# Attention scores from two float32r parts in two row halves of TensorE, with maxima over two banks and P·V by query half

## The edit

Q and K are split into two float32r parts instead of three bfloat16 ones, so a head's stack has 48 rows (three products of parts), 50 with the maxima. Two heads stand side by side in the stack, one from row 0 and one from row 64, and a matmul uses 64 rows. For the maxima two heads' matmuls fill two banks, and one VectorE reduction reads both. Scores are ordered by query half, then key tile, then head. ScalarE takes two neighbouring banks in one exponential where the rotation of three banks allows it, else one. P·V is summed for one query half at a time in one bank, which is copied out twice per group. The step that made the middle part on ScalarE and one of the two subtractions on VectorE are gone from each projected unit; the threshold of the ternary weights is computed after the last unit instead of before the fourteenth.

```diff
-        parts = [sb(sq_, f"parts{i}", [P, 3, L], BF16) for i in range(2)]
-        resid = [sb(sq_, f"resid{i}", [P, L]) for i in range(2)]
+        parts = [sb(sq_, f"parts{i}", [P, 2, L], F32R) for i in range(2)]
...
-            qst[i], kst[i] = sb(at, f"qst{i}", [P, GH, L], BF16), sb(at, f"kst{i}", [P, GH, L], BF16)
+            qst[i], kst[i] = sb(at, f"qst{i}", [P, GH // 2, L], F32R), sb(at, f"kst{i}", [P, GH // 2, L], F32R)
...
-        probs = [sb(pst, f"probs{i}", [P, L]) for i in range(2 * GH)]
+        probs = sb(pst, "probs", [P, NPT, HALF])
...
-        Q_PART, K_PART = (0, 0, 1, 0, 2, 1), (0, 1, 0, 2, 0, 1)
-        SR = 6 * DK
+        Q_PART, K_PART = (0, 0, 1), (0, 1, 0)
+        SR = 3 * DK
+        RT = P // 2
...
+        MP = GH * KT
...
-        score_bank = lambda c, e: (c + e) % 3
-        max_bank = lambda c, m: (3, 6, 7)[(c + m) % 3]
-        turn_bank = lambda c: max_bank(c + 1, 2)
+        def pair_of_maxima(m):
+
+            return m // 4, m // 2 % 2, m % 2
+
+        score_bank = lambda c, e: 4 + (c + e) % 3
+        max_banks = lambda m: slice(2 * (m % 2), 2 * (m % 2) + 2)
+        turn_bank = 2
+        pv_bank = 7
+        slot = lambda c, e: (4 * c + e) % NPT
+
+        def exponentials(c):
+
+            e, tiles = 0, GH * 2 * KT
+            while e < tiles:
+                width = 2 if (c + e) % 3 == (0, 1, 0)[c % 3] and e + 1 < tiles else 1
+                yield e, width
+                e += width
...
-                for e in range(2 * GH * KT):
...
+                for e, width in exponentials(c):
+                    at_least(act, score_done, i, 192, 64 * c + e + width)
+                    if e % GH == 0 or (e + width - 1) % GH == 0:
+                        at_least(act, pv_done, i, 48, 16 * c + (e + width - 1) // GH - NPT // GH + 1)
+                    if width == 2:
+                        nc.scalar.activation(probs[:, slot(c, e):slot(c, e) + 2, :], psum[:, score_bank(c, e):score_bank(c, e) + 2, :], ACT.Exp, scale=DK ** -0.5).then_inc(exp_done, 2)
...
-                at_least(dve, mx_done, i, 192, 64 * c + m + 1)
-                nc.vector.tensor_reduce(mx[c % 2][:, j, qt, a:a + 1], psum[:, max_bank(c, m), :], AX.X, ALU.max).then_inc(mx_read, 2)
+                qt, p, a = pair_of_maxima(m)
+                at_least(dve, mx_done, i, 3 * MP, MP * c + m + 1)
+                nc.vector.tensor_reduce(mx[c % 2][:, 2 * p:2 * p + 2, qt, a], psum[:, max_banks(m), :], AX.X, ALU.max).then_inc(mx_read, 1)
...
-                at_least(pe, mx_read, i, 2 * 192, 2 * (64 * c + m - 2))
-                mm(psum[:, max_bank(c, m), :], qst[c % 3][0:SR, j, P * qt:P * qt + P], kst[c % 3][0:SR, j, a * HALF:a * HALF + HALF], start=True, stop=True).then_inc(mx_done, 1)
+                at_least(pe, mx_read, i, 3 * MP, MP * c + m - 1)
+                for r in range(2):
+                    k = slice(RT * r, RT * r + SR)
+                    last = mm(psum[:, max_banks(m), :][:, r, :], qst[c % 3][k, p, P * qt:P * qt + P], kst[c % 3][k, p, a * HALF:a * HALF + HALF], start=True, stop=True)
+                last.then_inc(mx_done, 1)
...
-                n, a = e // 2, e % 2
-                kt, j = n // GH, n % GH
+                h, j = e // GH, e % GH
+                a, kt, p, k = h // KT, h % KT, j // 2, slice(RT * (j % 2), RT * (j % 2) + SR + 2)
                 at_least(pe, exp_done, i, 192, 64 * c + e - 2)
-                mm(psum[:, score_bank(c, e), :], kst[c % 3][0:SR + 2, j, P * kt:P * kt + P], qst[c % 3][0:SR + 2, j, a * HALF:a * HALF + HALF], start=True, stop=True).then_inc(score_done, 1)
+                mm(psum[:, score_bank(c, e), :], kst[c % 3][k, p, P * kt:P * kt + P], qst[c % 3][k, p, a * HALF:a * HALF + HALF], start=True, stop=True).then_inc(score_done, 1)
...
                 for h in range(2 * KT):
-                    kt, a = h // 2, h % 2
                     ahead_by = 1 if h < KT else 2
-                    for k in range(4):
+                    for k in range(2):
                         if g + ahead_by < NGRP:
-                            maximum(i, c + ahead_by, 4 * ((h + KT) % (2 * KT)) + k)
-                        scores(i, c, 4 * h + k)
+                            maximum(i, c + ahead_by, 2 * ((h + KT) % (2 * KT)) + k)
+                        for e in range(GH * h + 2 * k, GH * h + 2 * k + 2):
+                            if g == 0 and e == 2:
+                                pe.wait_ge(lo_ready, NU)
+                            scores(i, c, e)
...
-                    if kt > 0:
-                        gather(i, c, kt - 1, a)
+                    if h > 0:
+                        gather(i, c, h - 1)
                     elif g > 0:
-                        gather(i, c - 1, KT - 1, a)
+                        gather(i, c - 1, 2 * KT - 1)
```

More of the change, by code:

```diff
@@ L28 @@
 KT = L // P
+NPT = 12
 HID = 2048
@@ L231, in build @@
         st_x2 = sem("st_x2")
-        ld_qkv, hi_ready, r1_ready, mid_ready, lo_ready, qk_done = (sem(n) for n in ("ld_qkv", "hi_ready", "r1_ready", "mid_ready", "lo_ready", "qk_done"))
+        ld_qkv, hi_ready, lo_ready, qk_done = (sem(n) for n in ("ld_qkv", "hi_ready", "lo_ready", "qk_done"))
         xh_ready, xl_ready, wh_ready, wl_ready = (sem(n) for n in ("xh_ready", "xl_ready", "wh_ready", "wl_ready"))
@@ L260, in build @@
         f_added, out_ready = sem("f_added"), sem("out_ready")
-        Q_PART, K_PART = (0, 0, 1, 0, 2, 1), (0, 1, 0, 2, 0, 1)
-        SR = 6 * DK
+        Q_PART, K_PART = (0, 0, 1), (0, 1, 0)
+        SR = 3 * DK
+        RT = P // 2
         UNITS = [(b, w, c) for b in range(B) for c in range(KC) for w in range(2)]
         NU = len(UNITS)
-        first_maxima = [(0, m) for m in range(64)] + ["reduce", (1, 0), (1, 1), "turn"] + [(1, m) for m in range(2, 32)]
+        MP = GH * KT
+        first_maxima = [(0, m) for m in range(MP)] + ["reduce", (1, 0), "turn"] + [(1, m) for m in range(1, MP // 2)]
         def first_maxima_after(kind, n):
             if kind == "v":
-                at, count = 4 * (n - 5), 4
+                at = 2 * (n - 5)
             else:
-                at, count = 4 * (NT - 5) + 4 * (n - 2), 4
-            return first_maxima[at:at + count] if n >= (5 if kind == "v" else 2) else []
-        score_bank = lambda c, e: (c + e) % 3
-        max_bank = lambda c, m: (3, 6, 7)[(c + m) % 3]
-        turn_bank = lambda c: max_bank(c + 1, 2)
-        qk_banks = lambda u: slice(0, 2) if u % 2 == 0 else slice(4, 6)
-        v_bank = lambda t: (2, 5)[t % 2]
+                at = 2 * (NT - 5) + 2 * (n - 2)
+            return first_maxima[at:at + 2] if n >= (5 if kind == "v" else 2) else []
+        def pair_of_maxima(m):
[11 more added lines that the diff above has]
+                e += width
+        qk_banks = lambda u: slice(6, 8) if (u == 0 or (u > 1 and u % 2 == 1)) else slice(4, 6)
+        v_bank = lambda t: 6 + t % 2
         x3_bank = lambda t: t % 4 if t >= NT - 4 else 4 + t % 4
@@ L358, in load_stack, with rows @@
             def load_stack(i, c, which=(0, 1)):
-                rows = lambda w, n: qk_dram[w, n].rearrange("(g j d) t -> g d j t", j=GH, d=DK)[i * 3 + c] if isinstance(i, int) else \
-                    qk_dram[w, n].rearrange("(g j d) t -> g d j t", j=GH, d=DK)[bass.ds(i * 3 + c, 1)].rearrange("o d j t -> (o d) j t")
+                def rows(w, n, r):
+                    heads = qk_dram[w, n].rearrange("(g p r d) t -> r g d p t", p=GH // 2, r=2, d=DK)[r]
+                    return heads[i * 3 + c] if isinstance(i, int) else heads[bass.ds(i * 3 + c, 1)].rearrange("o d p t -> (o d) p t")
+                if isinstance(i, int) and i * 3 + c < 3:
+                    sp.wait_ge(ones_ready, i * 3 + c + 1)
                 for st, w, order in [((qst, 0, Q_PART), (kst, 1, K_PART))[k] for k in which]:
-                    for m, n in enumerate(order):
-                        sp.dma_start(st[c % 3][DK * m:DK * m + DK, :, :], rows(w, n)).then_inc(ld_stack[c % 3], 16)
+                    for r in range(2):
+                        for m, n in enumerate(order):
+                            sp.dma_start(st[c % 3][RT * r + DK * m:RT * r + DK * m + DK, :, :].bitcast(F32), rows(w, n, r)).then_inc(ld_stack[c % 3], 16)
             def load_v(i, c):
@@ L373, in load_nm @@
                 for r, src in ((0, nmh), (1, nml)):
-                    sp.dma_start(nm_dram[r], src[:, :]).then_inc(st_nm, 16)
+                    sp.dma_start(nm_dram[r], src[:, :].bitcast(F32)).then_inc(st_nm, 16)
                 at_least(sp, st_nm, i, 3 * 32, 32 * (c + 1))
-                sp.dma_start(qst[c % 3][SR:SR + 2, :, :].rearrange("r j t -> r (j t)"), nm_dram.rearrange("r p t -> r (p t)")).then_inc(ld_nm[c % 3], 16)
+                for r in range(2):
+                    sp.dma_start(qst[c % 3][RT * r + SR:RT * r + SR + 2, :, :].bitcast(F32), nm_dram.rearrange("n (p r q) t -> r n p (q t)", p=GH // 2, r=2)[r]).then_inc(ld_nm[c % 3], 16)
             def store_parts(u):
@@ L480, in _ @@
```

(109 more changed lines are left out.)

53 lines of the change are left out of this document (19 added, 34 removed).

## The computation

```python
def proj(w):
    y = jnp.einsum('bsd,ed->bse', x, w)
    return y.reshape(B, S, HEADS, D_K).transpose(0, 2, 1, 3)
q, k, v = (proj(w_q), proj(w_k), proj(w_v))          # B=2, S=1024, HEADS=32, D_K=16
scores = jnp.einsum('bhqd,bhkd->bhqk', q, k) / jnp.sqrt(jnp.float32(D_K))
attn = jax.nn.softmax(scores, axis=-1)
out = jnp.einsum('bhqk,bhkd->bhqd', attn, v)
out = out.transpose(0, 2, 1, 3).reshape(B, S, HIDDEN)
return jnp.einsum('bse,oe->bso', out, w_o)
```

## The kernel as it stood

| | us |
|---|---|
| three runs | 1746.79, 1752.1, 1753.17 (median 1752.1) |
| span of the profiled execution, the time the profile has for it | 1743.3 |

### One profiled run, no edit

How to read it: one execution, slowest core, us unless ns; L and a number is a source line. 1 busy time by engine, 2 the same in 40 slices (tenths; PEclk the granted TensorE clock), 3 DMA queues, 4 the chain that set the end, 5 groups by cost and what they waited for, 6 DMA issues and landing times.

```text
span 1743.3 us, 24942 instructions
## 1 busy us (share of the span) xinstructions
PE 1601.1 (92%) x7476; PEld 790.7 (45%) x7476; DVE 1086.5 (62%) x1821; ACT 818.5 (47%) x1456; POOL 350.0 (20%) x247
## 2 busy tenths in 40 slices
PE   4777788998999999999999999999988999999996
PEld 2444455443575222222222222222224688888885
DVE  6734455433787888878888888888516623333333
ACT  1333222134354777767767767777880222222221
POOL 6344310021010666666620000000000000000000
PEclk8888689999999999999999999999999999999998
DMA  8000020139863443444433322223056500101010
GB/s 265 6 6 6 0 73 1 48 110 266 209 218 136 92 89 81 96 103 93 93 69 57 56 45 44 46 47 49 8 134 169 156 1 1 49 0 48 0 49 25
DMA packets 101061, 132.72 MB, mean 76 GB/s; under 512 B 14048, under 2 KB 55648, under 8 KB 100896
## 3 DMA queue, kind: packets, MB, share of 16 engines
q1 hardware_dynamic: 93880, 105.64, 25.2%
q0 software_dynamic: 6912, 25.17, 4.9%
q10 hardware_dynamic: 136, 0.28, 0.1%
HBM read 92.52 MB, written 38.54 MB: 75 GB/s over the span
## 4 chain that ended last, share of the span: by engine, by line
PE 76%; issue 8%; DVE 7%; POOL 3%; ACT 2%; DMA 2%; SPq 1%; DVEq 0%; POOLq 0%; ACTq 0%
PE psum L1441 14%; PE psum L1318 14%; PE psum L1431 12%; PE psum L1501 10%; PE psum L1514 5%; PE psum L1307 3%; PE psum L1480 2%; PE psum L1360 2%; PE psum L1263 2%; PE psum L1351 1%; PE psum L1349 1%; PE psum L1350 1%; PE psum L1266 1%; POOL rstd L553 1%; ACT probs L747 1%
## 5 line engine op out<-in xcount | busy, mean ns | idle before, releaser
L1006 DVE TENSOR_REDUCE mx<-psum 128x1 f32<-128x512 f32 x1024 | 639.7, 684 | 143.4 <-PE psum L1318 141.9
L747 ACT ACTIVATE probs<-psum 128x512 f32<-128x512 f32 x1024 | 531.8, 602 | 197.9 <-PE psum L1431 197.7
L1318 PE MATMUL psum<-kst,qst 96*128 96x512 bf16 x1024 | 386.1, 384 | 26.9 <-DVE nml L1020 8.9
L1431 PE MATMUL psum<-qst,kst 98*128 98x512 bf16 x1024 | 384.2, 383 | 7.2 <-ACT probs L747 6.5
L1441 PE MATMUL psum<-probs,vg 128*32 128x512 f32 x2048 | 273.6, 607 | 0.1
L1318 PEld LDWEIGHTS psum<-kst,qst 96*128 96x128 bf16 x1024 | 97.7, 97 | 359.4 <-DVE mx L1006 273.9
L1501 PE MATMUL psum<-x3h,tern_sb 128*128 (+1 forms) x512 | 199.3, 389 | 0.8 <-DVE x3l L1139 0.8
L1501 PE MATMUL psum<-x3l,tern_sb 128*128 (+1 forms) x512 | 199.2, 389 | 0.0
L625 POOL TENSOR_TENSOR rstd<-varr,mhalf 128x4 f32<-128x4 f32 x8 | 8.1, 1014 | 844.3 <-DVE varr L1126 844.3
L1168 DVE SCALAR_TENSOR_TENSOR hid<-psum,pc,sg 128x512 f32<-128x512 f32 x64 | 48.1, 751 | 176.5 <-ACT sg L779 176.5
L1431 PEld LDWEIGHTS psum<-qst,kst 98*128 98x128 bf16 x1024 | 98.6, 98 | 104.2 <-ACT probs L747 42.9
(11 more groups left out here) (196 smaller groups left out, 1705.8 us busy)
## 6 DMA issues: line engine op xcount, KB each, us to landing
wabs<-tern POOLq DMA_DIRECT2D x24, 512.0 KB, 4.7
qk_dram<-parts SPq DMA_DIRECT2D x16, 768.0 KB, 3.5
qst<-qk_dram SPq DMA_DIRECT2D x96, 128.0 KB, 4.3
kst<-qk_dram SPq DMA_DIRECT2D x96, 128.0 KB, 7.1
wraw<-tern POOLq DMA_DIRECT2D x24, 512.0 KB, 3.8
v_dram<-vpad SPq DMA_DIRECT2D x16, 512.0 KB, 3.7
vg<-v_dram SPq DMA_DIRECT2D x16, 512.0 KB, 5.9
x1t<-x_feat SPq DMA_DIRECT2D x4, 1024.0 KB, 11.4
```

The lines of the kernel that those rows point to most:

```text
L747: nc.scalar.activation(probs[n % (2 * GH)][:, a * HALF:a * HALF + HALF], psum[:, score_bank(c, e), :], ACT.Exp, scale=DK ** -0.5).then_inc ...
L1006: nc.vector.tensor_reduce(mx[c % 2][:, j, qt, a:a + 1], psum[:, max_bank(c, m), :], AX.X, ALU.max).then_inc(mx_read, 2)
L1318: mm(psum[:, max_bank(c, m), :], qst[c % 3][0:SR, j, P * qt:P * qt + P], kst[c % 3][0:SR, j, a * HALF:a * HALF + HALF], start=True, stop=T ...
L1431: mm(psum[:, score_bank(c, e), :], kst[c % 3][0:SR + 2, j, P * kt:P * kt + P], qst[c % 3][0:SR + 2, j, a * HALF:a * HALF + HALF], start=Tr ...
```

## Expected

TensorE bounds the loop before, VectorE next after it; 5 us saved in each of 14.5 groups and 3 us in the rest (77 us), some 6 us more, under 3 us lost: 1752 less 80, 1672 us, between 1615 and 1745.

## On the chip

The kernel now needs 9.5% more time.

The changed kernel takes 1917.8 us (median of 1901.1 to 1922.1) against 1749.4 us before: 1.095 times as long, with an interval of 1.089 to 1.101. The span of its profiled execution is 1919.9 us against 1743.3 us.

A forecast was written before the change was run, and what follows sets the result against it.

The forecast's parts named there:

- Two heads in the two row halves run at the same time: Loop's matmuls: two heads overlap, so a sixteenth of a group costs TensorE about 2.0 us, no longer the bound.
- TensorE stops being the bound and VectorE is next, about 39 us per group: Loop: VectorE's reads of 1024 at 1.15 us make 37 us per group, about 39 with small steps for maxima.
- The buffers are tight, so 42 us, not 39: Loop: two pairs of maxima banks, three score banks and one TensorE order raise the group estimate to 42 us.
- ScalarE drops to some 33 us: Loop: ScalarE's work per group, copies included, falls to some 33 us.
- TensorE, waiting more, is granted the lower clock: Loop: clock as in first 300 us (0.85), a sixteenth takes 3.1 us, 1790 us in all; chance of slower 0.13.
- Some 6 us from the projections: Projected units: half as many early-maxima slots and two engine steps less per unit give some 6 us more.

## Looking back

### Why the prediction was wrong

The main cause is the exponential over two score banks. Put alone into the kernel before, it made it 96 us slower (1752.1 to 1848.0 us, 46.65 to 52.3 us or more per group) although ScalarE then has less to do; taken out of the changed kernel alone (every exponential over one bank), it gave back 115 of the 168 us (1917.8 to 1803.2 us). In the two profiled executions some 75 us of that are the shorter step at full clock (14 groups of 53.1 and of 47.75 us). With three banks for scores, two of them come free only when the wide exponential ends. TensorE's matmuls run in program order (moving the gather ahead of a waiting score, with the same work, made a group up to 4.3 us shorter), so the score that waits for such a bank holds back everything behind it: the gather of 1.0 us, the next maxima, the next scores. In the steps looked at ScalarE then waits 0.9 to 1.9 us for those scores, and VectorE for the maxima.

- "Two heads in the two row halves run at the same time": right. Pairs of matmuls start 0.24 us apart and last 0.40 us, as long as a single one. The Trainium skill's page "TensorE: Matmul & The Clock Gate", Part 3, says that matmuls on different row groups run concurrently, and the trace agrees.
- "TensorE stops being the bound and VectorE is next, about 39 us per group": the engine sums were right and no longer told the time. Two reads of 1024 take 2.36 us, 1.18 each, as forecast (1.15). But VectorE was busy for 38.4 of the 53 us of a group. The Trainium skill's page "TensorEngine Tiling (Array Packing)", section PSUM Bottleneck, warns that tiling speeds up TensorE and not the emptying of the banks; the loop here shows a step beyond that, in which the emptying engine has time to spare and the order of the work binds.
- "The buffers are tight, so 42 us, not 39": this step failed. The allowance of 3 us was 14 (53.1 less 39). Of the 11.1 us by which a group exceeded the forecast 42, the wide exponentials were 5.4 (53.1 to 47.7), and the place of the gather in TensorE's order, with single exponentials, 4.3 more (47.8 to 43.5). It was a guess beside a sum of busy times; the chain of waits should have been laid out: which score waits for which exponential, and what stands behind it in TensorE's order.
- "ScalarE drops to some 33 us": right (32.7 us of a group of 53), and the saving was counted as harmless or good. A wide exponential saves about 0.1 us (0.92 to the next one, against twice 0.52 us), and frees the first of its banks about 0.4 us later (after 1.02 us instead of 0.60).
- Even with single exponentials a group took 47.7 us. The halved matmuls gained nothing there, because the step was a chain of the same 2.9 us: first exponential, fourth score, gather, maxima, score, exponential. The kernel before has the same hand-overs, but there TensorE's own work fills 2.8 of the 2.95 us of a step; that the chain lay hidden behind it is a reading, not tested. With the gather moved ahead of the fourth score and the work unchanged, a group took 43.5 us, and VectorE was busy for 38.4 of it. That is close to the group that the prediction had in mind (42 us), and of the kernels run only this order reached it.
- "TensorE, waiting more, is granted the lower clock": this was named as the way to end slower, together with halves that don't overlap, and priced at 1790 us; it was at work. In the changed kernel the granted clock was at 0.50 for some 24 to 34 us behind each of three standstills of 2.5 to 3.1 us at the loop's back edges, and through the last one and a half groups. From the times of the groups this cost up to 34 us in the loop, and in this last piece some 37 us (107.6 us, against the 70.6 us of the old kernel with wide exponentials at full clock), if that kernel is a fair stand-in. The fastest of the altered kernels (exponentials over one bank, the gather ahead of the fourth score), at 43.5 us per group, had it too: its 14 groups took 45 us more than 14 times 43.5 us (before, 12 us more than 14 times 46.65), and its last piece 77 us against 60 before, which is where the gain of the shorter step went (1758.3 us in all, no less than before). What it would take at full clock throughout was not measured.
- "Some 6 us from the projections" can't be read from the runs. The first group's maxima, made before any exponential runs, were closed at 497.4 us before, at 494.4 us in the changed kernel, and at 483.0 us with single exponentials alone, though the two do the same work up to there: profiled executions differ by more than the term.

Open: why the clock falls so readily in the kernels with two row halves. The old kernel with wide exponentials kept 1.00 through its last one and a half groups with TensorE busy for 45.66 of 60 us, and the changed kernel lost it there, behind groups with a higher share (41.10 of 53 us), so the busy time that the profile shows doesn't order the two. They differ in data type, rows per matmul and order; these were not told apart. A matmul added to fill TensorE's wait gave no single answer: added to the changed kernel, it left the clock low for longer in the loop and made the kernel slower (2071.7 us); added to the kernel with single exponentials, it went with a clock of 1.00 through these last one and a half groups (64.8 us, against 94.7 us at 0.50 without it), and the loop lost more than that (769.2 against 694.2 us for 14 groups).

### What to carry to other kernels

When the bounding engine is relieved, lay out the loop of waits, hand-over by hand-over, before taking the next engine's busy sum as the new time: with few buffers the chain through an in-order engine may be as long as the bound that was removed. Reading two buffers in one instruction was a loss here, where only three rotate, since it frees them late and together; count what waits for the first of them. Put work whose inputs are ready ahead of an instruction that must wait: moving the four P·V matmuls ahead of one score took a group from 47.8 to 43.5 us with no other change. With two buffers still read at once it was worth only 2.3 us, and the whole time did not fall (1922.4 us).

### What was not expected of the hardware

The granted clock came back late once the loop was slow at it. At the loop's three back edges the changed kernel runs no matmul for 2.5, 3.1 and 2.7 us, and behind them the clock was at 0.50 for some 24, 34 and 24 us, with TensorE shown busy for 4.2 to 4.9 of every 5 us in most of the longest of these. The old kernel with wide exponentials stands still for nearly as long (2.5, 3.0 and 2.4 us), and its clock was back at 1.00 within 10 us each time; before the change it fell behind only one of the three. Summed over slices of 5 us from 560 us to the end of the attention, the low clock adds up to about 10 us before, 20 us in the old kernel with wide exponentials, and 224 us in the changed kernel.

A matmul with zero weights went with another clock. In the one and a half groups behind the last maxima, in the one profiled execution of each, the changed kernel with exponentials over one bank was granted 0.50 for some 85 us with TensorE shown busy for 18.70 of 20 us; with a matmul added to 13 of 16 steps of a group it was granted 1.00 throughout, and they took 64.8 us instead of 94.7.
